# Two DMA queues reordered, more staging buffers, and the expert blocks' token tiles transposed by DMA

## The chip, the cores and the metric

The program runs on all 8 cores of one Trainium2 chip at once, each core with its own share of the tokens and no exchange between them. The metric is the device time of the slowest core in microseconds (us). Cores 0 to 3 form one die, cores 4 to 7 the other. In the profile PE is TensorE, ACT is ScalarE, DVE is VectorE, POOL is GpSimd and SP is SyncE; PEld is TensorE's weight load. SPq and POOLq are the instructions with which SP and POOL start DMAs. The profile calls the SP queue's transfers q1 (hardware_dynamic) and those of POOL q0 (software_dynamic).

## What is computed

`x` is 4 sequences of 4096 tokens with 1024 features, in float32. One transformer layer is computed without a serial dependence between its two halves: `x + attention(layernorm(x)) + experts(layernorm(x))`.

```python
xn = _layernorm(x)
# attention: latent projections, 16 heads of 64 + 32 rotary columns, clip to +-80, causal softmax
c_Q, c_KV = xn @ W_DQ.T, xn @ W_DKV.T
scores = clip(q @ k.T, -80, 80);  weights = softmax(scores / sqrt(96));  attn = (weights @ v) @ W_O.T
# experts: 8 routed, the best 2 of each token, and one shared
gates = sigmoid(xf @ Wg);  vals, idx = top_k(gates, 2);  vals = vals / vals.sum(-1)
shared = silu(xf @ Ws1) * (xf @ Ws3) @ Ws2
routed = sum over the token's 2 experts of  w * ((silu(xf @ We1[e]) * (xf @ We3[e])) @ We2[e])
out = x + attn + (shared + routed) / 3
```

## The kernel before, in words

Two cores share a sequence. Each computes keys and values for all 4096 tokens and everything else for its own 2048 (16 tiles of 128). All engines run programs written out by hand and meet through semaphores. A core's work has these stages.

1. **Normalize, project, gate** (32 tiles). SP loads x, DVE normalizes, PE transposes and projects. SP also stores the own normalized tiles to DRAM (`xn_tok`).
2. **Queries and routing** (L545 to L566). PE makes 16 pieces X of the rotary (`pr`, `ps`) and plain (`pq`) queries. DVE turns a piece into `qr_t` (L756 to L762), and for every four pieces SP stores `qr_t` with four DMAs into `q_all` (L341 to L345). There are two `qr_t` buffers: DVE's pieces 8 to 11 wait for the stores of pieces 0 to 3. Between pieces 11 and 12 DVE computes for each token its two experts' slots, and for each block which expert's weights it needs (`widx`).
3. **Slots.** SP fills the slot table `xn_slot` (5888 rows of DRAM) with zeros from `zrow`, 46 DMAs of 256 KB (L337 to L339); later POOL scatters the own tiles into it, 32 indirect DMAs (L434 to L438), each after a load `sc_x` by SP. POOL also converts the expert weights: `convert` (L424) copies one chunk of 128 x 8192 elements from float32 in DRAM (`d_we`) to bfloat16 in DRAM (`d_wb`), 4 MB read and 2 MB written. An expert has 6 chunks (four with columns of W1 and W3, two with halves of W2); `NCONV` = 5 of them are converted, 40 in all: 4 before the scatter, 36 after it.
4. **Attention** for 8 pairs of heads, 640 units. PE computes scores (L609), ACT their exponential (L1005), DVE the clamp and the mask (L889 to L896), PE the product with the values (L623). Keys and values of the next pair are built by PE and copied by DVE on the way; those of the first pair come before the first unit (L580, L859). ACT begins its units only after all zeros have landed (`s_zero`) and routing is done, because `zrow` lies in the bytes of `pt_buf`.
5. **Output projection** (L636): 32 pieces of 128 x 512. DVE copies each to `yst` (4 buffers, L909), SP stores it to `res_tok` (L358).
6. **Experts**, 19 blocks. Blocks 0 to 14 are routed: even ones have 4 tiles of 128 slots (512 columns, "big"), odd ones 2 tiles ("small"). Blocks 15 to 18 are the shared expert on the 16 own tiles. Per block PE does 16 pairs of up projections (L667, L673), with ACT's silu and DVE's product after them, and two y pieces per tile (L687), which use the two W2 chunks. The weights come through `ring`, 7 buffers of one chunk, which POOL loads in order as soon as PE releases one: a converted chunk by one indirect DMA from `d_wb` (L468), an unconverted one by four from `d_we`, cast on the way (L472), the shared expert's six chunks with a plain casting DMA (L464), once. DVE copies a routed y piece to `yst` (L929) and SP stores it to `y_slot` (L384).

The tokens of a block have to lie with features on partitions (`xT`, two buffers). Before the change SP loads a tile as it is (`xg`, 4 buffers, L376), PE transposes it with 8 matmuls against the identity between two y pieces of the block before (`transposes`, L641 to L649), and ACT copies the result from PSUM (`evict`, L1009 to L1013). A block's first up projection waits for the last of these copies (L657).

In blocks 15 to 18 DVE adds up per tile o the attention part (`rest`), x (`xob`) and the two experts' rows that POOL gathers (`y1b`, `y2b`, L405 to L412), and then the two y pieces; SP stores `rest` as the output (L398). `rest`, `xob`, `y1b`, `y2b` have two buffers each. For tile o + 2 SP waits until output o has landed (L400) and then loads both.

## Time and profile before

| | us |
|---|---|
| median of the runs shown (three: 2627.73, 2639.68, 2849.85) | 2639.68 |
| the profiled execution's own time | 2617.79 |
| its span, on core 1, the slowest | 2616.2 |
| median span of cores 0 to 3 / of cores 4 to 7 | 2608.6 / 2593.0 |
| busy: PE / PEld / ACT / DVE / POOL | 2272.6 / 1182.3 / 969.6 / 957.1 / 218.2 |
| attention units of core 1, first to last exponential | 444.5 to 1129.0 |
| output projection of core 1 | 1132.8 to 1222.6 |
| first up projection / end | 1233.1 / 2616.2 |

The profile is of one execution. All rows below are of core 1 unless they say otherwise. A row of the timeline gives start, duration, engine, line and operation, and in brackets how long the engine was idle before it and what ended that. In the chain of waits (the work that ended last, followed back) "issue" is time in which nothing that the profile shows was waited for.

### The profile page before, as it was taken

Reading aid. Unit: us, or ns where it says so; the run is one execution under the profiler, and the core shown is the slowest. Engines: PE = TensorE matmul, PEld = TensorE weight load, DVE = VectorE, ACT = ScalarE, POOL = GpSimd, SP = SyncE. Lnnn points to the kernel's source line nnn. Section 1 sums busy time; section 2 is a strip of 40 time slices with the busy share of each in tenths; the row PEclk is TensorE's granted clock in tenths of the full one; section 3 lists DMA queues with packets and bytes.
Section 4 is the critical chain, followed back from the end, with each engine's and each line's share of the span. In section 5 each row is a group of like instructions: output and inputs, shape, how many; then the busy total and the mean of one; then the engine's idle time right before and its main releaser. Section 6 shows DMA issues by size and latency. Waiting matters only on the chain.

```text
span 2616.2 us, 37772 instructions; the slowest of 8 cores (2587.0 to 2616.2 us)
## 1 busy us (share of the span) xinstructions
PE 2272.6 (87%) x12944; PEld 1182.3 (45%) x12944; DVE 957.1 (37%) x1905; ACT 969.6 (37%) x1347; POOL 218.2 (8%) x259
## 2 busy tenths in 40 slices
PE   4889053999999989867999999999999999888988
PEld 3555022444444444323464646464646464344443
DVE  4554043666666666522121222122212121133233
ACT  2444021899999999920111111111111111111110
POOL 0000015000000000010010111111111110011010
PEclk9999576999999999988999999999999999999999
DMA  6629948999999998994395959595959599352252
GB/s 160 159 92 192 152 120 183 111 109 112 113 112 111 111 109 105 117 237 173 143 271 191 273 188 277 188 284 180 288 178 289 169 276 180 121 177 82 96 161 97
DMA packets 101798, 437.28 MB, mean 167 GB/s; under 512 B 10208, under 2 KB 34272, under 8 KB 87920
## 3 DMA queue, kind: packets, MB, share of 16 engines
q0 software_dynamic: 32000, 318.95, 60.9%
q1 hardware_dynamic: 68896, 115.37, 13.7%
q8 instruction: 113, 1.85, 0.3%
q14 instruction: 69, 0.57, 0.1%
q10 hardware_dynamic: 720, 0.55, 0.1%
HBM read 503.63 MB, written 149.42 MB: 250 GB/s over the span
## 4 chain that ended last, share of the span: by engine, by line
PE 72%; DMA 7%; SPq 5%; ACT 5%; DVE 5%; issue 4%; another core or an unknown queue 2%; ACTq 0%; DVEq 0%
PE pu L667 17%; PE pu L673 16%; PE py L687 14%; PE ps_s L609 9%; PE ps_at L623 7%; SPq L339 5%; ACT pt_buf L1005 4%; PE ps_b L580 2%; DMA res_tok<-yst 2%; PE ps_m L488 2%; PE ps_s L636 1%; DMA xob<-x_seq 1%; DMA out<-rest 1%; DMA masks<-d_masks 1%
## 5 line engine op out<-in xcount | busy, mean ns | idle before, releaser
L1005 ACT ACTIVATE pt_buf<-ps_s 128x1024 bf16<-128x1024 f32 (+3 forms) x640 | 547.3, 894 | 53.3 <-PE ps_s L609 43.2
L1024 ACT ACTIVATE silu_t<-pu 128x512 bf16<-128x512 f32 (+1 forms) x304 | 157.6, 519 | 940.7 <-PE pu L673 869.0
L667 PE MATMUL pu<-xT,ring 128*128 128x512 bf16 (+1 forms) x2432 | 480.6, 341 | 13.6 <-ACT xT L1012 13.6
L687 PE MATMUL py<-ring,hbuf 128*128 128x512 bf16 x1984 | 452.4, 386 | 37.0 <-DVE rest L943 28.2
L673 PE MATMUL pu<-xT,ring 128*128 128x512 bf16 (+1 forms) x2432 | 480.2, 340 | 0.0
L921 DVE TENSOR_TENSOR hbuf<-silu_t,pu 128x512 bf16<-128x512 bf16 (+1 forms) x304 | 179.1, 589 | 718.1 <-ACT silu_t L1024 715.3
L609 PE MATMUL ps_s<-q_all,k_buf 96*128 96x512 bf16 (+3 forms) x1280 | 340.5, 347 | 69.5 <-ACT pt_buf L1005 62.4
L623 PE MATMUL ps_at<-pt_buf,v_buf 128*128 128x512 bf16 (+3 forms) x1280 | 340.0, 347 | 2.5 <-DVE pt_buf L896 2.0
L667 PEld LDWEIGHTS pu<-xT,ring 128*128 128x128 bf16 x2432 | 237.7, 98 | 206.8 <-issue 16.5
L673 PEld LDWEIGHTS pu<-xT,ring 128*128 128x128 bf16 x2432 | 238.3, 98 | 192.6 <-issue 2.2
L687 PEld LDWEIGHTS py<-ring,hbuf 128*128 128x128 bf16 x1984 | 194.5, 99 | 267.8 <-issue 55.4
L889 DVE TENSOR_SCALAR pt_buf<-pt_buf 128x1024 bf16<-128x1024 bf16 x384 | 160.2, 423 | 189.0 <-ACT pt_buf L1005 187.9
L609 PEld LDWEIGHTS ps_s<-q_all,k_buf 96*128 96x128 bf16 x1280 | 103.1, 97 | 241.3 <-issue 177.8
L929 DVE COPY yst<-py 128x512 f32<-128x512 f32 x92 | 63.7, 692 | 277.3 <-PE py L687 234.2
L1012 ACT COPY xT<-pt 128x1024 bf16<-128x1024 bf16 x62 | 62.7, 1012 | 274.6 <-PE pt L647 266.8
L623 PEld LDWEIGHTS ps_at<-pt_buf,v_buf 128*128 128x128 bf16 x1280 | 112.1, 97 | 86.4 <-issue 10.0
L580 PE MATMUL ps_b<-wuv,c_kv 128*128 128x128 bf16 x1024 | 101.1, 230 | 46.7 <-issue 27.6
L468 POOL DMA_INDIRECT ring<-d_wb,widx x75 | 70.6, 941 | 809.8 <-PE pu L673 608.8
L580 PEld LDWEIGHTS ps_b<-wuv,c_kv 128*128 128x128 bf16 x1024 | 80.8, 103 | 90.6 <-issue 48.8
L896 DVE SCALAR_TENSOR_TENSOR pt_buf<-pt_buf,masks 128x256 bf16<-128x256 bf16 x256 | 102.9, 417 | 17.3 <-ACT pt_buf L1005 17.2
L585 PE MATMUL ps_b<-c_kv,wuk 128*128 128x512 bf16 x256 | 93.1, 379 | 4.0 <-DVE k_buf L864 4.0
L636 PE MATMUL ps_s<-wo_sb,attn 128*128 128x512 bf16 x256 | 66.7, 424 | 25.9 <-DVE yst L909 23.5
(135 smaller groups left out, 1389.8 us busy)
## 6 DMA issues: line engine op xcount, KB each, us to landing
d_wb<-d_we POOLq DMA_DIRECT2D x40, 2048.0 KB, 239.0
y_slot<-yst SPq DMA_DIRECT2D x92, 256.0 KB
x_tile<-x_seq SPq DMA_DIRECT2D x32, 512.0 KB, 4.9
ring<-d_we POOLq DMA_DIRECT2D x6, 2048.0 KB
xn_slot<-zrow SPq DMA_DIRECT2D x46, 256.0 KB, 4.3
xg<-xn_slot SPq DMA_DIRECT2D x46, 256.0 KB, 14.7
res_tok<-yst SPq DMA_DIRECT2D x32, 256.0 KB, 2.4
rest<-res_tok SPq DMA_DIRECT2D x16, 512.0 KB
```

The lines of the kernel that those rows point to most:

```text
L339: eng.dma_start(out=d_xg[128 * i:128 * i + 128, :].rearrange("p (r c) -> p r c", c=256), in_=zrow[:].unsqueeze(1).to_broadcast([128, 4, 25 ...
L580: t = eng.matmul(ps_b[P % 2][:, 128 * part:128 * part + 128], ckv_v[:, kk, 128 * cc:128 * cc + 128], wuv[:, 1024 * kk + 128 * hp:1024 * kk ...
L609: t = eng.matmul(ps_s[par][:, 512 * j:512 * j + w], k_buf[h % 3][0:96, 128 * cc:128 * cc + 128], q_all[0:96, q0:q0 + w], start=True, stop= ...
L623: t = eng.matmul(ps_at[T % 2][:, 512 - w:512], v_buf[hp % 2][:, 192 * cc + 64 * p:192 * cc + 64 * p + 128], pt_buf[V % 4][:, 512 * j:512 * ...
L667: eng.matmul(pu1[U % 2][:, 0:N], w[:, c0:c0 + 128], xT_v[p][:, kk, 0:N], start=(kk == 0), stop=(kk == 7))
L673: t = eng.matmul(pu3[U % 2][:, 0:N], w[:, c0:c0 + 128], xT_v[p][:, kk, 0:N], start=(kk == 0), stop=(kk == 7))
L687: t = eng.matmul(py[Y % 2][:, 0:512], h_v[p][:, kk, 128 * t_:128 * t_ + 128], ring[k % RING][:, 512 * kk:512 * kk + 512], start=(kk == 0), ...
L889: eng.tensor_scalar(out=pt_buf[U % 4][:], in0=pt_buf[U % 4][:], scalar1=EHI, scalar2=ELO, op0=ALU.min, op1=ALU.max).then_inc(s_pt, 1)
L896: eng.scalar_tensor_tensor(out=pv[:, :, 0:128], in0=pv[:, :, 0:128], scalar=ELO, in1=masks[:].rearrange("p (b n) -> p b n", b=2), op0=ALU. ...
L921: eng.tensor_tensor(out=h_v[p][:, m, 0:N], in0=silu_t[U % 2][:, 0:N], in1=pu3[U % 2][:, 0:N], op=ALU.mult).then_inc(s_h, 1)
L1005: eng.activation(out=pt_v[U % 4][:, :, 0:w], in_=ps_s[U % 2][:].rearrange("p (b n) -> p b n", b=2)[:, :, 0:w], func=AF.Exp, scale=SCALE).t ...
L1024: eng.activation(out=silu_t[U % 2][:, 0:N], in_=pu1[U % 2][:, 0:N], func=AF.Silu).then_inc(s_silu, 1)
```

## The change

- Queue order. SP's 46 zero DMAs move behind the 16 stores of `q_all`. POOL starts its first four conversions only after these stores have landed (`s_qrd`). ACT's wait for all zeros stays.
- `NCONV` goes from 5 to 4: 32 chunks are converted (4 before the scatter, 28 after), and of each routed block's six chunks two instead of one come from float32 with four casting DMAs. The host's table `d_route` follows `NCONV`.
- The output projection's pieces go to `ost`, 8 buffers of their own, instead of the 4 of `yst`.
- `rest` has 4 buffers. SP loads `rest` of tile o + 3 right after it starts output o, waiting only for the landing of output o - 1, and `xob` of tile o + 3 after DVE's sum for tile o + 1. `rest` and `xob` have semaphores of their own.
- `xg`, PE's transposes, their PSUM buffers `pt` and ACT's copies go. SP writes `xT` directly from DRAM with `dma_start_transpose`, one per tile (62 in all), as soon as the up projections of the block two before are done.

```diff
-NCONV = 5
+NCONV = 4
...
-    xg = [sb(f"xg{i}", [128, D], BF16, BASE + 77184 + 2048 * i) for i in range(4)]
...
+    ost = [sb(f"ost{i}", [128, 512], F32, BASE + 60800 + 2048 * i) for i in range(8)]
...
 def sync_program(eng):
...
-        eng.wait_ge(s_zrow, 1)
-        for i in range(NSLOT // 128):
-            eng.dma_start(out=d_xg[128 * i:128 * i + 128, :].rearrange("p (r c) -> p r c", c=256),
-                          in_=zrow[:].unsqueeze(1).to_broadcast([128, 4, 256])).then_inc(s_zero, 16)
 
         for m in range(4):
             eng.wait_ge(s_qr, 4 * m + 4)
             for k in range(4):
                 eng.dma_start(out=q_all[64:96, TOK * (4 * m + k):TOK * (4 * m + k) + TOK],
                               in_=qr_t[m % 2][32 * k:32 * k + 32, :]).then_inc(s_qrd[m % 2], 16)
+        eng.wait_ge(s_zrow, 1)
+        for i in range(NSLOT // 128):
+            eng.dma_start(out=d_xg[128 * i:128 * i + 128, :].rearrange("p (r c) -> p r c", c=256),
+                          in_=zrow[:].unsqueeze(1).to_broadcast([128, 4, 256])).then_inc(s_zero, 16)
...
             eng.dma_start(out=d_res[128 * o:128 * o + 128, 512 * dh:512 * dh + 512],
-                          in_=yst[c % 4][:]).then_inc(s_res[c % 4], 16)
+                          in_=ost[c % 8][:]).then_inc(s_res[c % 8], 16)
         def load_rest(o):
-            eng.dma_start(out=rest[o % 2][:], in_=d_res[128 * o:128 * o + 128, :]).then_inc(s_rl[o % 2], 16)
-            eng.dma_start(out=xob[o % 2][:], in_=d_x[256 * o:256 * o + 128, :]).then_inc(s_rl[o % 2], 16)
+            if o >= 4:
+                eng.wait_ge(s_out[o % 4], 16 * (o // 4))
+            eng.dma_start(out=rest[o % 4][:], in_=d_res[128 * o:128 * o + 128, :]).then_inc(s_rl[o % 4], 16)
+            if o >= 2:
+                eng.wait_ge(s_comb, o - 1)
+            eng.dma_start(out=xob[o % 2][:], in_=d_x[256 * o:256 * o + 128, :]).then_inc(s_xo[o % 2], 16)
...
+                if b >= 2:
+                    eng.wait_ge(s_u, 16 * (b - 1))
                 for t in range(nt):
-                    x = TILE0[b] + t
-                    if x >= 4:
-                        eng.wait_ge(s_ft, x - 3)
-                    eng.dma_start(out=xg[x % 4][:],
-                                  in_=table[row0 + 128 * t:row0 + 128 * t + 128, :]).then_inc(s_xg[x % 4], 16)
+                    eng.dma_start_transpose(out=xT_v[b % 2][:, :, 128 * t:128 * t + 128],
+                                            in_=table[row0 + 128 * t:row0 + 128 * t + 128, :]).then_inc(s_xt[b % 2], 16)
...
                     eng.wait_ge(s_fin, o + 1)
-                    eng.dma_start(out=d_out[128 * o:128 * o + 128, :], in_=rest[o % 2][:]).then_inc(s_out[o % 2], 16)
-                    if o + 2 < OWN:
-                        eng.wait_ge(s_out[o % 2], 16 * (o // 2 + 1))
-                        load_rest(o + 2)
+                    eng.dma_start(out=d_out[128 * o:128 * o + 128, :], in_=rest[o % 4][:]).then_inc(s_out[o % 4], 16)
+                    if o + 3 < OWN:
+                        load_rest(o + 3)
...
 def gpsimd_program(eng):
...
+        for i in range(2):
+            eng.wait_ge(s_qrd[i], 128)
         chunks = [(e, c) for c in range(NCONV) for e in range(8)]
         for c in chunks[:4]:
             convert(*c)
...
 def tensor_program(eng):
...
         eng.wait_ge(s_woc, 32)
-        for x in range(TILE0[1]):
-            transposes(x)
         for b in range(NB):
             kind, _, nt, _ = BLOCKS[b]
             N, p = 128 * nt, b % 2
-            eng.wait_ge(s_xt, TILE0[b + 1])
+            eng.wait_ge(s_xt[b % 2], 16 * sum(k[2] for k in BLOCKS[b % 2:b + 1:2]))
...
                 t.then_inc(s_y, 1)
-                if ahead:
-                    transposes(ahead.pop(0))
...
 def vector_program(eng):
...
             eng.wait_ge(s_wo_mm, c + 1)
-            if c >= 4:
-                eng.wait_ge(s_res[c % 4], 16 * (c // 4))
-            eng.tensor_copy(yst[c % 4][:], ps_s[c % 2][:, 0:512]).then_inc(s_woc, 1)
-        for i in range(4):
-            eng.wait_ge(s_res[i], 16 * (OWN // 2))
+            if c >= 8:
+                eng.wait_ge(s_res[c % 8], 16 * (c // 8))
+            eng.tensor_copy(ost[c % 8][:], ps_s[c % 2][:, 0:512]).then_inc(s_woc, 1)
...
 def scalar_program(eng):
...
-        def evict(x, b):
-            t_ = x - TILE0[b]
-            eng.wait_ge(s_ft, x + 1)
-            eng.copy(out=xT_v[b % 2][:, :, 128 * t_:128 * t_ + 128],
-                     in_=pt[x % 2][:].rearrange("p (k n) -> p k n", k=8)).then_inc(s_xt, 1)
-
-        for x in range(TILE0[1]):
-            evict(x, 0)
...
-            if b + 1 < NB:
-                for x in range(TILE0[b + 1], TILE0[b + 2]):
-                    evict(x, b + 1)
```

The order of SP's DMAs shows it at three places. Numbers behind a name are buffers. First, between the last stage-1 store and the scatter's loads, before (`qts` is the second rotary table, `sc_x` a tile to be scattered):

```order
L336 DMA qts<-d_rope_qs 128x2048
L339 DMA xn_slot<-zrow 512x1x256 x46
L345 DMA q_all<-qr_t_145 32x2048 x4
L345 DMA q_all<-qr_t_146 32x2048 x4
L345 DMA q_all<-qr_t_145 32x2048 x4
L345 DMA q_all<-qr_t_146 32x2048 x4
L353 DMA sc_x_50<-xn_tok 128x1024
```

and in the changed kernel:

```order
L335 DMA qts<-d_rope_qs 128x2048
L340 DMA q_all<-qr_t_151 32x2048 x4
L340 DMA q_all<-qr_t_152 32x2048 x4
L340 DMA q_all<-qr_t_151 32x2048 x4
L340 DMA q_all<-qr_t_152 32x2048 x4
L344 DMA xn_slot<-zrow 512x1x256 x46
L352 DMA sc_x_50<-xn_tok 128x1024
```

The 46 zero DMAs have changed places with the 16 query stores, and are now right ahead of the scatter's loads. Second, SP around the y stores of block 1 (the four of `y_slot`), before:

```order
L376 DMA xg_107<-xn_slot 128x1024
L376 DMA xg_108<-xn_slot 128x1024
L376 DMA xg_105<-xn_slot 128x1024
L376 DMA xg_106<-xn_slot 128x1024
L384 DMA y_slot<-yst_122 128x512
L384 DMA y_slot<-yst_123 128x512
L384 DMA y_slot<-yst_124 128x512
L384 DMA y_slot<-yst_125 128x512
```

and in the changed kernel:

```order
L378 DMA_TRANSPOSE xT_99<-xn_slot 128x8x128 x4
L386 DMA y_slot<-yst_118 128x512
L386 DMA y_slot<-yst_119 128x512
L386 DMA y_slot<-yst_120 128x512
L386 DMA y_slot<-yst_121 128x512
```

Block 2's tiles are in the same place of the queue as before, as four transposing DMAs that write `xT` itself. Third, SP at the first two outputs, in block 15, before:

```order
L361 DMA rest_126<-res_tok 128x1024
L362 DMA xob_118<-x_seq 128x1024
L361 DMA rest_127<-res_tok 128x1024
L362 DMA xob_119<-x_seq 128x1024
L398 DMA out<-rest_126 128x1024
L361 DMA rest_126<-res_tok 128x1024
L362 DMA xob_118<-x_seq 128x1024
```

and in the changed kernel:

```order
L362 DMA rest_130<-res_tok 128x1024
L365 DMA xob_114<-x_seq 128x1024
L362 DMA rest_131<-res_tok 128x1024
L365 DMA xob_115<-x_seq 128x1024
L362 DMA rest_132<-res_tok 128x1024
L365 DMA xob_114<-x_seq 128x1024
L400 DMA out<-rest_130 128x1024
L362 DMA rest_133<-res_tok 128x1024
```

After the first output `rest_126` was reloaded at once, the buffer that the output had just been started from; now `rest_133` is loaded, which is free.

## Rows read from the trace of the kernel before

**Rows 1.** The page's first line.
```profile
span 2616.2 us, 37772 instructions; the slowest of 8 cores (2587.0 to 2616.2 us)
```

**Rows 2.** Waits from 130 to 360 us: engine, line, waited for, total, times, longest.
```profile
PE pr L547 <- DVE qr_t L762: 71.0, 2, 69.1
```

**Rows 3.** Timeline of SP's DMA issues, at the zeros.
```profile
209.31 6.25 SPq L339 DMA_DIRECT2D xn_slot<-zrow  x7
...
224.90 62.26 SPq L339 DMA_DIRECT2D xn_slot<-zrow  x1
...
313.62 16.09 SPq L339 DMA_DIRECT2D xn_slot<-zrow  x17
```

**Rows 4.** A piece of the chain of waits (start, duration): the last query store lands.
```profile
372.17 4.59 DMA q_all<-qr_t
```

**Rows 5.** POOL's timeline: the first conversions, and those behind the scatter.
```profile
224.57 1.50 POOL L426 DMA_DIRECT2D d_wb<-d_we  x3
...
423.11 15.96 POOL L426 DMA_DIRECT2D d_wb<-d_we  x32
```

**Rows 6.** DVE's timeline on core 1 while POOL scatters.
```profile
413.98 0.69 DVE L859 CAST v_buf<-ps_b 128x512 bf16<-128x512 f32 x1 [27.93 <-remote]
425.76 1.29 DVE L859 CAST v_buf<-ps_b 128x512 bf16<-128x512 f32 x2 [11.09 <-remote]
```

**Rows 7.** One line's instructions: the exponentials of core 1, then core 4, first to last.
```profile
L1005 ACT ACTIVATE pt_buf<-ps_s x640: 378/1018/1025, 444.5 to 1129.0; 128x1024 bf16<-128x1024 f32 x160
...
L1005 ACT ACTIVATE pt_buf<-ps_s x640: 378/1018/1025, 403.6 to 1089.0; 128x1024 bf16<-128x1024 f32 x160
```

**Rows 8.** The same view: the scatter's DMAs of core 4.
```profile
L437 POOL DMA_INDIRECT xn_slot<-sc_x,slot_i x32: 954/960/1071, 377.5 to 421.8; - x32
```

**Rows 9.** The same view: the output projection on core 1, then core 4.
```profile
L636 PE MATMUL ps_s<-wo_sb,attn x256: 376/379/634, 1132.8 to 1222.6; 128*128 128x512 bf16 x128
...
L636 PE MATMUL ps_s<-wo_sb,attn x256: 376/379/634, 1092.9 to 1212.2; 128*128 128x512 bf16 x128
```

**Rows 10.** Timeline: POOL's first ring load; PE's last 18 output pieces; first up projection.
```profile
1129.66 1.19 POOL L468 DMA_INDIRECT ring<-d_wb,widx  x1 [87.00 <-PE ps_s L609]
...
1190.06 32.93 PE L636 MATMUL ps_s<-wo_sb,attn 128*128 128x512 bf16 x144 [1.99 <-DVE yst L909]
...
1233.07 3.57 PE L667 MATMUL pu<-xT,ring 128*128 128x512 bf16 x8 [1.35 <-ACT xT L1012]
```

**Rows 11.** PE's timeline at the end of block 1 and the start of block 2.
```profile
1358.90 0.61 PE L647 MATMUL pt<-ident_bf,xg 128*128 128x128 bf16 x8
1359.35 3.62 PE L687 MATMUL py<-ring,hbuf 128*128 128x512 bf16 x16
...
1364.87 1.89 PE L667 MATMUL pu<-xT,ring 128*128 128x512 bf16 x8 [1.46 <-ACT xT L1012]
```

**Rows 12.** Stretches: length, busy PE, PEld, DVE, ACT, POOL, then PEclk, DMA share, GB/s.
```profile
1252.00:1259.00 7.00, 7.00 (x34) 3.14 (x32) 1.37 (x2) 1.19 (x2) 0.00 (x0) 1.00 0.80 302
1308.00:1320.00 12.00, 12.00 (x58) 5.54 (x57) 2.08 (x3) 0.00 (x0) 2.83 (x3) 1.00 0.93 176
...
1291.34:1420.28 128.94, 127.48 (x754) 71.57 (x752) 26.04 (x44) 21.77 (x38) 16.93 (x18) 1.00 0.77 233
```

**Rows 13.** DMA view, 1290 to 1425 us: issues, KB each, median us to landing.
```profile
xg<-xn_slot SPq DMA_DIRECT2D x6, 256.0 KB, 14.2
```

**Rows 14.** Pieces of the chain of waits in blocks 14 and 15.
```profile
2204.60 25.69 DMA y_slot<-yst
...
2292.22 3.45 PE py L687 x16
...
2308.05 8.84 DMA xob<-x_seq
2322.09 9.84 PE py L687 x32
```

**Rows 15.** Waits from 2237 us to the end.
```profile
PE py L687 <- DVE rest L943: 28.2, 4, 7.4
```

More of the change, by code:

```diff
@@ L231, in build_program @@
     py = [pst(f"py{i}", [128, 512], F32, es_ps) for i in range(2)]
-    pt = [pst(f"pt{i}", [128, 1024], BF16, es_ps) for i in range(2)]
     es_ps.close()
@@ L305, in build_program @@
     s_woc = sem("s_woc")
-    s_ft = sem("s_ft")
-    s_xt = sem("s_xt")
     s_u = sem("s_u")
@@ L475, in gpsimd_program @@
             eng.wait_ge(s_yst[i], 16 * (YUNIT0[NROUTED] // 4))
+        for i in range(8):
+            eng.wait_ge(s_res[i], 16 * (OWN // 4))
         for o in range(OWN):
```

50 lines of the change are left out of this document (22 added, 28 removed).

## The prediction

> **What bounds the kernel now.** I read the page first, then the spans of the cores, the waits and the timelines of the queues where PE stands still, and last the stretches of the expert blocks. The reader is to see five places.
>
> The profiled execution has a span of 2616.2 us on core 1 [rows 1]. *Queries:* PE waits 69.1 us for DVE [rows 2]; DVE waits for query stores that stand behind the zeros in SP's queue. The zeros went at 7 in 6.25 us until POOL's first conversions began at 224.57; then one issue took 62.26 us, and the flow came back at 313.62, 17 in 16.09 us [rows 3, 5]. So four conversions hold SP's queue for 89 us. *Before attention:* on core 1 DVE stood 27.93 and 11.09 us with its keys and values while POOL scattered [rows 6]. Core 4 had no such hold: its exponentials start at 403.6, core 1's at 444.5, and both take about 685 us [rows 7], although core 4's scatter (377.5 to 421.8) ran into its attention [rows 8]. *Output projection:* 89.8 us on core 1, 119.3 on core 4 [rows 9]. Its last 18 pieces, at 32.93 us, took 1.83 each [rows 10]; 32 at that pace are 59. The rest is waiting for `yst`, whose stores share the DMA engines with conversions (until 1129.66, when the first ring load starts) and seven ring loads. *Routed blocks:* PE is busy 127.48 of 128.94 us in a pair of a big and a small block, at full clock, with the DMA engines at 0.77 [rows 12]; only fewer PE instructions can help here. *Shared blocks:* four stalls of 28.2 us in all for `rest` [rows 15], behind an output store and the load that waits for it [rows 14].
>
> **The change, part by part**, on core 1, against the profiled execution's 2617.8 us.
>
> *Zeros and conversions.* The 69.1 us go [rows 2]: the last query store, landed at 376.8 [rows 4], now lands near 307. But ACT still waits for all zeros. They start near 303 and the four conversions near 307, the same meeting as before, only earlier in the zeros' course: 4 or 5 are through, some 3 get through in the 89 us, and the other 38 take 35 us at 0.93 each [rows 3]. With a landing like the query store's 4.6 us that gives 436, and the first exponential at 437 instead of 444.5: **-8**. The 69 us have become a wait of ACT for zeros. On core 4 the same arithmetic is +33.
>
> *The scatter* now runs beside the first units of attention. If POOL holds DVE on cores 0 to 3 as it did (39.0 us, [rows 6]), the hold, which before lay ahead of 444.5 and is paid for in that number, is new time in attention. Bounds: 0, as on core 4 [rows 7, 8], and 39. Units run a little ahead of DVE, so I take **+35**: the row is of the same core and the same 32 DMAs.
> The Trainium skill, *SBUF — State Buffer*, section "Who interferes with whom", says that only instructions using the pair of ports that DVE and GpSimd share can block each other, for one instruction at a time. By that rule this term would be near 0; core 1's 27.93 us disagrees, core 4's agrees.
>
> *Fewer conversions.* 36 took from 423.11 to 1129.66 [rows 5, 10], 19.6 us each. Now the scatter starts near 436 and ends near 480; 28 end near 1029. Attention ends near 437 + 685 + 35 = 1157. Their end is covered by attention with more than 120 us to spare, so five of seven chunks are in the ring beforehand. In the output projection the loads left are one converted (0.80 x 7 = 5.6 us of all engines) and one unconverted chunk (0.93 x 12 = 11.2, [rows 12]). With 8 buffers that hold 14 us of pieces, PE runs at its pace: 59 for 89.8, **-31** (core 4: -60). At worst half of the excess stays, -15.
>
> *Start of the blocks.* From the last output piece to the first up projection 10.1 us passed [rows 10], loading, four transposes and copies. Now four transposing DMAs issued at the same moment: **0**; between -4 and +10, since no row shows one. A plain tile took 14.2 us to land among ring loads [rows 13], and here the engines are nearly free.
> By *DMA: Bandwidth & Descriptors*, section "Latency and other measured facts", in the Trainium skill, a DMA transpose moves 261 GB/s, so a 256 KB tile would be about 1.0 us (an estimate from the page); no row here shows it.
>
> *Routed blocks.* A tile's transposes take PE 1359.35 - 1358.90 = 0.45 us, and a big block starts 1.46 us late for ACT's copy [rows 11]. In the 14 changes from block 0 to block 14 that is 42 x 0.45 + 7 x 1.46 = 29: **-29**, if tiles and weights come in time. Tiles: a big block's four are issued at the start of the small block. At 3.45 us for 16 matmuls of full width [rows 14] its 512 up projections of half width take 55 / 2 = 27.6 us and its 4 y pieces 13.8, together 41; the landing of 14.2 [rows 13] fits nearly three times. Weights: a pair's DMA engines are busy 0.77 x 128.94 = 99 us; two chunks now unconverted add 2 x (11.2 - 5.6) = 11: 110 of 124.8, a share of 0.88. Seven buffers carry more than a block's use. Cost 0, but the cover is thin: if it is gone, each microsecond missing is paid on PE, seven times.
>
> *Block 14* keeps its 25.69 us wait for `y_slot` stores beside the shared expert's loads [rows 14]; only four transposes go: **-2**.
>
> *Shared blocks.* The 28.2 us go [rows 15], as does the slow clock after each stall (9.84 instead of 6.9 us for two pieces [rows 14], four times: 11.8), and 12 x 0.45 = 5.4 of transposes: 45. What is late next is the gather: two tiles are 13.8 us of PE, and gather, landing and DVE's sum come near that. I leave 2 us per block: **-37**; at worst, if `xob` at 8.84 stays late, -20.
>
> ACT's 62 copies cost nothing on the path besides the 1.46. The sum is -8 + 35 - 31 + 0 - 29 - 2 - 37 = -72, 2546 in the profiled execution's measure. On cores 4 to 7, of 2593.0 in the median, it is lower: 2593 + 33 - 60 - 68 = 2498. The runs shown stand 10 and 22 us above the profiled one (one stands 232 above, and I do not count on that); I add 9: **2555 us**.
>
> **The rivals.**
> *A, no hold of DVE in attention.* For it: core 4's first units ran beside its scatter and attention took no longer there [rows 7, 8]. Against: all that is seen of cores 0 to 3. Then 2555 - 35 = 2520. The Trainium skill's page *SBUF — State Buffer*, cited above, would lead to this time.
> *B, the DMA engines bound the routed pairs.* For it: 0.88 by sum and 0.77 before. Against: seven buffers. There are 14.8 us to spare per pair, for six tiles; from 2.5 us more of all engines per transposed tile than a plain one the pair becomes longer, at 4 us by 9 us, seven times 65: 2620, range 2580 to 2670.
> *C, slower: transposes starve behind the ring loads.* In rows 3 the zeros, in short pieces, all but stood still beside the long pieces of the conversions. If a transposing DMA is cut into short pieces too, a big block's four need more than the small block's 41 us, SP's y stores wait behind them, and PE stands until the ring is full and the queue is empty. From three times the 14.2 us it decides; at 20 us per big block it is 7 x 20 = 140, the edge of slower, at 38 us 266: 2555 + 266 = 2820. Against: these are ring pieces, not conversions, and plain tiles pass them.
> The Trainium skill, *DMA: Bandwidth & Descriptors*, "Queues, rings and completion order", says that an engine takes turns between queues, a packet each; with several pieces in a packet that would make C unlikely. Rows 3 do not show several going through per turn.
> *D, the zeros aren't held.* Then all land by 350 and attention starts 86 us sooner: 2469. Only the head start of 26 us was different before, so little speaks for it.
>
> **How the numbers follow.** Forecast 0.43 (its own range 2530 to 2580), A 0.23, B 0.15, C 0.13, D 0.06. A measurement of this kernel tells about 2% from no change: 2587 and 2692. Forecast, A and D are faster, and a part of B; B mostly the same; C slower. Faster 0.73, same 0.15, slower 0.12. Leaving out C, D and B's upper end, the range is 2495 to 2640.
>
> **What the profile after would show.** PE's query stage without the long idle; SP's zeros from about 303, one issue of tens of us, ACT's first exponential near 437 with a wait of about 100 us; on cores 0 to 3 DVE idle for tens of us within the first 50 us of attention (A: not). POOL's first ring load before attention ends; the output projection 57 to 65 us long. A pair of blocks 124 to 126 us, no wait of PE for `xT` or `ring` (B: for `ring`, DMA share at 1; C: for `xT` at the big blocks). Blocks 15 to 18 at 83 to 86 us each. I am wrong if the first exponential is far from 437 on any core, or if transposes take longer to land than 41 us.

## The result, and the profile after

The changed kernel took 3050.84 us in the median of four runs (3035.61 to 3120.64), the kernel before beside it 2633.7 (2616.97 to 2849.85). The ratio is 1.159, with a 95% interval of 1.149 to 1.169. The forecast was 2555 us in a range of 2495 to 2640. It was wrong by 496 us, and in sign. In some runs of every kernel one die shows a lower granted clock and takes longer; ratios leave these runs out, medians do not, and a run without it is called undisturbed below.

The page of the changed kernel, its slowest core 0, answers to [rows 1]. In the strips, a digit or number is a fortieth of the span, 75.9 us. A row of a queue gives its packets, MB and share of the time of all 16 engines; the second q1 is of the kernel before.

```profile
span 3034.1 us, 36566 instructions; the slowest of 8 cores (2868.1 to 3034.1 us)
PE   4888218999899886890946949595592880799999
PEclk9999659999999998995978979797796895899999
GB/s 158 148 79 53 120 277 134 112 110 111 111 111 13 36 112 268 134 181 128 138 143 164 215 162 169 200 157 182 112 164 109 158 135 139 121 160 139 153 144 86
q1 hardware_dynamic: 125440, 115.37, 26.0%
q1 hardware_dynamic: 68896, 115.37, 13.7%
L661 PE MATMUL pu<-xT,ring 128*128 128x512 bf16 (+1 forms) x2432 | 495.1, 348 | 439.8 <-DMA xT<-xn_slot 393.3
```

In the second half PE's nines are broken up by fours and fives. The group's idle time is what to read: of 439.8 us, 393.3 ended when a transposing load into `xT` landed. The queue of SP's DMAs (q1) has 125440 packets where it had 68896, for the same 115.37 MB, and takes 26.0% of 3034 us where it took 13.7% of 2616. The waits of PE on that core (total, times, longest):

```profile
PE pu L661 <- DMA xT<-xn_slot: 393.3, 8, 97.2
PE pu L661 <- issue: 46.5, 2, 38.4
PE pu L667 <- issue: 38.3, 1, 38.3
PE py L680 <- DVE rest L933: 12.0, 3, 5.9
```

The eight waits for `xT` are 49 us each on average; the first of them is the start of block 0 (10.3), the seven later ones are 55 each. The two rows that end in "issue" are another cost: 85 us in three stands. The longest of them, in block 3 (start, duration, idle before), and the queue of instructions in the stretch 1580:1586:

```profile
1547.13 0.60 PE L661 MATMUL pu<-xT,ring 128*128 128x256 bf16 x4
1586.17 1.04 PE L661 MATMUL pu<-xT,ring 128*128 128x256 bf16 x4 [38.44 <-issue]
q8 instruction: 1, 0.02, 1.1%
```

PE stopped in the middle of eight matmuls, where the kernel has no wait, and went on 2.4 us after that one packet of 16 KB of instructions had started. In the expert blocks of all eight cores there are 25 such stands of over 2 us, 48 to 85 us a core, and each ended 2.3 to 2.6 us after the start of a packet of this queue. The kernel before has none there, nor have runs 1, 5 to 9 and 12 to 17; runs 2 to 4 have them. So it seems that PE's own program came late too; this is inferred from the times, and no run was made for it.

The timeline of SP's DMA issues, blocks 0 to 5 (start, duration, line, count), answers to [rows 11, 12]:

```profile
1226.72 8.46 SPq L378 DMA_TRANSPOSE xT<-xn_slot  x6
1297.54 24.55 SPq L386 DMA_DIRECT2D y_slot<-yst  x8
1322.18 101.91 SPq L378 DMA_TRANSPOSE xT<-xn_slot  x4
1424.19 9.83 SPq L386 DMA_DIRECT2D y_slot<-yst  x4
1434.12 6.41 SPq L378 DMA_TRANSPOSE xT<-xn_slot  x2
...
1524.19 84.39 SPq L378 DMA_TRANSPOSE xT<-xn_slot  x4
```

Six tiles were issued in 8.46 us ahead of block 0. The four of block 2 held SP for 101.91 us while the ring loads of the small block ran beside them (run 13 shows that these are the reason); the four y stores stood behind. Over all cores and the seven later big blocks the four took 17 to 113 us, 84 in the median. What the DMA queues did in the stretch 1326:1442, and PE in it (busy time, the clock, the DMA share and GB/s at the end of the row):

```profile
q0 software_dynamic: 1884, 14.64, 61.9%
q1 hardware_dynamic: 7099, 2.95, 56.0%
1360.00:1438.00 78.00, 2.59 (x13) 0.98 (x10) 0.70 (x2) 0.00 (x0) 1.89 (x2) 0.54 1.22 123
```

The engines are full (1.22; a share above 1 means that packets' times overlap) and move 123 GB/s. SP's queue, with a sixth of the bytes, takes nearly as much engine time as the ring's (q0): 0.560 x 16 x 116 / 7099 = 0.146 us a piece. Of the 7099, 6 x 1024 = 6144 are the pieces of six tiles, of 256 bytes; the rest are mostly y stores. PE's clock falls to 0.54 of full speed, close to the lower of its two levels (1.2 GHz), while it stands. A pair of a big and a small block took 128 to 132 us before and takes 125 to 235 now, by the first silu of each big block on all eight cores.

Outside the routed blocks, the first and last exponentials on core 0 and on core 4, and the output projection on core 0:

```profile
L995 ACT ACTIVATE pt_buf<-ps_s x640: 377/1019/1025, 419.2 to 1137.1; 128x1024 bf16<-128x1024 f32 x160
L995 ACT ACTIVATE pt_buf<-ps_s x640: 378/1018/1025, 423.6 to 1108.8; 128x1024 bf16<-128x1024 f32 x160
L641 PE MATMUL ps_s<-wo_sb,attn x256: 376/379/634, 1140.9 to 1224.8; 128*128 128x512 bf16 x128
```

Attention starts near 420 on both, lasts 718 us on core 0 and 685 on core 4 (before: 685 on both, [rows 7]). The output projection takes 84 us, 86 on core 4, where 59 were forecast. POOL's issues on core 0 say why:

```profile
1048.20 0.55 POOL L446 DMA_DIRECT2D wo_sb<-woT  x1 [573.24 <-PE ps_b L590]
1048.73 2.08 POOL L427 DMA_DIRECT2D d_wb<-d_we  x4
1132.87 1.01 POOL L471 DMA_INDIRECT ring<-d_wb,widx  x1 [82.05 <-PE ps_s L614]
```

The last four conversions are written behind POOL's wait for the place of W_O, which PE gives free at 1048 however few conversions there are. They keep the ring from starting until 1132.87. (The row names PE as what ended that wait; the kernel's own wait there is for the last conversion, and in run 8, without the four behind it, the ring starts at once.) The kernel before had them in the same place, behind W_O's load at 1040.04:

```profile
1040.58 2.08 POOL L426 DMA_DIRECT2D d_wb<-d_we  x4
```

### The profile page after: what moved, and what is told of

It is laid out like the page before. It is cut to its first block, busy times and chain, and to the rows that moved or that the text cites. A ratio compares the mean times of both kernels' runs of the same rounds, so it can differ in the third digit from the quotient of the medians.

```text
span 3034.1 us, 36566 instructions; the slowest of 8 cores (2868.1 to 3034.1 us)
## 1 busy us (share of the span) xinstructions
PE 2249.6 (74%) x12448; PEld 1153.6 (38%) x12448; DVE 958.1 (32%) x1905; ACT 907.4 (30%) x1285; POOL 256.6 (8%) x296
## 3 DMA queue, kind: packets, MB, share of 16 engines
q1 hardware_dynamic: 125440, 115.37, 26.0%
## 4 chain that ended last, share of the span: by engine, by line
PE 60%; another core or an unknown queue 11%; SPq 7%; issue 7%; DMA 6%; ACT 4%; DVE 4%; ACTq 0%; DVEq 0%; POOL 0%; POOLq 0%
PE pu L661 14%; PE pu L667 13%; PE py L680 11%; PE ps_s L614 7%; PE ps_at L628 6%; ACT pt_buf L995 4%; SPq L344 4%; SPq L378 3%; DMA xT<-xn_slot 2%; PE ps_m L493 2%; DMA res_tok<-ost 2%; PE ps_b L585 1%; DMA y2b<-y_slot,slot_i 1%; PE ps_s L641 1%
## 5 line engine op out<-in xcount | busy, mean ns | idle before, releaser
L661 PE MATMUL pu<-xT,ring 128*128 128x512 bf16 (+1 forms) x2432 | 495.1, 348 | 439.8 <-DMA xT<-xn_slot 393.3
L667 PE MATMUL pu<-xT,ring 128*128 128x512 bf16 (+1 forms) x2432 | 485.0, 343 | 38.3 <-issue 38.3
L680 PE MATMUL py<-ring,hbuf 128*128 128x512 bf16 x1984 | 436.3, 382 | 12.1 <-DVE rest L933 12.0
L475 POOL DMA_INDIRECT ring<-d_we,widx x120 | 113.0, 942 | 332.3 <-PE pu L667 223.8
L471 POOL DMA_INDIRECT ring<-d_wb,widx x60 | 56.7, 944 | 945.3 <-PE pu L667 764.5
L885 DVE TENSOR_SCALAR pt_buf<-pt_buf 128x768 bf16<-128x768 bf16 (+2 forms) x192 | 55.5, 289 | 146.8 <-ACT pt_buf L995 125.6
```

The costliest lines, as they stand in the source:

```text
L475: eng.indirect_dma_start(out=ring[k % RING][:, 2048 * i:2048 * i + 2048], out_offset=None, in_=d_we, in_offset=rows, element_offset=2048 * ...
L661: eng.matmul(pu1[U % 2][:, 0:N], w[:, c0:c0 + 128], xT_v[p][:, kk, 0:N], start=(kk == 0), stop=(kk == 7))
L667: t = eng.matmul(pu3[U % 2][:, 0:N], w[:, c0:c0 + 128], xT_v[p][:, kk, 0:N], start=(kk == 0), stop=(kk == 7))
L680: t = eng.matmul(py[Y % 2][:, 0:512], h_v[p][:, kk, 128 * t_:128 * t_ + 128], ring[k % RING][:, 512 * kk:512 * kk + 512], start=(kk == 0), ...
```

## The experiments

Fifteen kernels (the numbers 10 and 11 are not used). The kernel before was run beside each; ratios are to it. **T** is my theory: the transposing loads cost the time, by what happens between them and the ring loads.

**1. The transposes back on PE and ScalarE**, all other parts of the change kept:

```
-  eng.dma_start_transpose(out=xT_v[b % 2][...], in_=table[...])
+  eng.dma_start(out=xg[x % 4][:], in_=table[...])   # and transposes(x) on PE, evict(x, b) on ScalarE
```

> The changed kernel, but the token tiles come as before: a plain load to xg, eight transposes on PE, one copy on ScalarE. Theory T (the transposing loads cost the time: in the small blocks they and the ring loads hold each other up, and PE waits 49 us per big block for xT, 393 us on core 0): the wait for xT goes, and what is left of the change is the hold of DVE in attention on cores 0 to 3 (+33), the earlier first exponential (-20) and the output projection (-6): 2560 to 2660 us, about 2630. Rival N (the third f32 chunk of every expert, which NCONV = 4 leaves to the ring, fills the DMA engines, and whatever is loaded beside it comes late): 2800 us or more, with PE waiting for ring chunks or for xg in the big blocks.

Measured: 2620.95 us, ratio 0.998 (0.995 to 1.001). T is met, N is not: all the loss is in the transposing loads, and all the rest of the change is worth nothing on the slowest core. PE waited 10.2 us for ScalarE's copies into `xT` on core 7; a pair took 128 to 132 us.

**2. Only the transposing loads**, in the kernel before (the reverse edit, NCONV = 5).

> The kernel before with one change: the token tiles come transposed by DMA, issued as in the changed kernel. NCONV stays 5. Theory T: the whole of the loss, about +400 us, so 2950 to 3100 us, and a wait of PE for xT of 40 us or more in each of the eight big routed blocks. Rival N: with one f32 chunk of six instead of two the ring leaves room, and the time is 2650 to 2800 us. Rival O (the other repairs made the loss): 2550 to 2650 us.

Measured: 3087.58 us, ratio 1.174 (1.166 to 1.181), with 334.6 us of waiting for `xT` on core 0. This part alone makes the loss. T's 40 us or more in each big block held on average (334.6 over eight), with 70.2 as the longest.

**3. `NCONV = 5` in the changed kernel.**

> The changed kernel with NCONV = 5: one f32 chunk of six is left to the ring per expert, not two, and eight more conversions run in attention. Theory T: the number of 256-byte pieces stays, the ring has a seventh less to read: 2950 to 3060 us, the wait for xT is at least 300 of its 393 us. Rival N: 2650 to 2800 us.

Measured: 3129.86 us in the median; the one undisturbed run took 3078.55, above the upper end of T and far from rival N. The wait for `xT` was 333.6 us on core 2, as T wanted, but 171 to 282 on the other cores of its die, and 251.4 on core 6, the slowest, with 97.5 more for `yst`, whose stores stand in the same queue.

**4. A third `xT` buffer**, loads asked for a block earlier:

```
-  if b >= 2: eng.wait_ge(s_u, 16 * (b - 1))       # then the loads of block b
+  if a >= 3: eng.wait_ge(s_u, 16 * (a - 2))       # a = b + 1; xT_v[a % 3]
```

> The changed kernel with a third xT buffer, so that the transposing loads of a block are issued one block earlier; same loads, same bytes, same pieces. Theory T (the transposing loads are slow but there is DMA time for them once they start earlier): a big block's tiles have about 70 us more to land in; the wait of PE for xT falls from 393 us to under 120 us, and the time is 2680 to 2850 us. Rival X (in the small blocks the sum of transposing loads and ring loads is more than the DMA engines can do, so an earlier issue only moves the wait to the ring chunks): 2920 to 3050 us, with PE waiting for ring loads instead.

Measured: 2942.03 us in the median; the undisturbed runs took 2904.45 and 2905.16. That is between the ranges, 15 us under X's and 54 over T's, and T was wrong that an earlier start is enough. The waits of PE on core 2:

```profile
PE py L682 <- DVE yst L920: 207.8, 5, 63.5
PE py L682 <- DMA ring<-d_we,widx: 43.3, 2, 31.0
PE pu L663 <- DMA xT<-xn_slot: 10.5, 1, 10.5
```

The wait for `xT` is gone and another has its place: SP stands in its transposing loads, its y stores come late, and PE waits for `yst`. The chain of waits of this kernel has SP's L380, the transposing loads, as 24.8% of the span. X foresaw waits for the ring; that is the smaller row.

**5. Plain loads in runs of 256 bytes** in the place of the transposing ones, and **6. in runs of 2 KB for the big blocks:**

```
-  eng.dma_start_transpose(out=xT_v[b % 2][:, :, 128 * t:128 * t + 128], in_=tile)
+  eng.dma_start(out=xT_v[b % 2][:, :, 128 * t:128 * t + 128], in_=tile.rearrange("p (k n) -> p k n", k=8))
+  eng.dma_start(out=xT[b % 2][:, 1024 * t:1024 * t + 1024], in_=tile)      # run 6, nt == 4
```

> The changed kernel with each transposing load replaced by a plain load of the same tile into the same buffer at the same place in SP's program, written in runs of 256 bytes (8 per row, 1024 per tile, as many pieces as the transposing load left in the trace). It leaves out that the tiles are transposed. Theory P (the number of 256-byte pieces is the cost, whatever does them): the wait for xT stays above 250 us and the time is 2900 to 3150 us. Rival Q (it is the transposing that is slow beside other loads, not the size of the pieces): the wait for xT is under 60 us and the time 2560 to 2680 us.

> As the run before, but the tiles of the big blocks are loaded in runs of 2 KB (128 per tile); those of the small blocks stay in runs of 256 bytes. It leaves out that the tiles are transposed. Theory P: the big blocks' tiles, whose wait is the cost, now land within 15 to 40 us as the 2 KB rows of the kernel before did: 2560 to 2700 us. Theory Q: the same. Rival R (any load at this place of the queue is late, because two xT buffers let it start only after block b - 2's up projections): 2800 us or more.

Measured: 2790.91 us (ratio 1.057, 1.050 to 1.064) and 2595.64 us (0.985, 0.977 to 0.992). Neither P nor Q holds alone, and rival R falls. By the ratios, times 2630, the size of the big blocks' pieces costs (1.057 - 0.985) = 190 us, and that the pieces are transposed a further (1.159 - 1.057) = 268; PE's stands for its program are within the 268, since run 5 has none. In run 5 PE waited 227.3 us for `xT` on core 0, 28 a block. Its queues in the stretch 1316:1376, to be set beside those of the changed kernel above, and SP's issue of the four tiles in run 5 and in run 6:

```profile
q0 software_dynamic: 1750, 12.70, 82.8%
q1 hardware_dynamic: 6816, 2.63, 17.7%
xT<-xn_slot SPq DMA_DIRECT2D x4, 256.0 KB, 28.3
1303.18 63.61 SPq L378 DMA_DIRECT2D xT<-xn_slot  x4
1303.41 1.94 SPq L379 DMA_DIRECT2D xT<-xn_slot  x4
```

Here a piece takes 0.177 x 16 x 60 / 6816 = 0.025 us, a sixth of the transposed one, and the ring gets 82.8% of the engines. (Both figures are means with the y stores in them; the 256-byte pieces alone take 0.156 and 0.020.) A load lands 28.3 us after its issue, which is no later than the 32.9 of run 6. The difference is in SP: it is through with four tiles of 2 KB rows in 1.94 us and stands 63.61 us in four of 256-byte runs (63 to 71 on all cores), so the last tile is asked for too late. For 6816 packets of SP's queue 1750 of the ring's went, 3.9 to one.

**7. No conversion ahead of the scatter** (on the kernel of run 1):

```
-  for c in chunks[:4]: convert(*c)      # with its wait for the query stores
   eng.wait_ge(s_zero, 16 * (NSLOT // 128))
   ... scatter ...
-  for c in chunks[4:-4]: convert(*c)
+  for c in chunks[0:-4]: convert(*c)
```

> The kernel with the transposes back on PE and ScalarE, and one change of order more: no conversion runs before the scatter, all 32 come behind it. Theory Z (the four early conversions hold the zeros, and with them the first exponential): the 46 zeros take 45 to 60 us instead of 115, the first exponential is at 345 to 365 us instead of 421, and since the conversions have slack until W_O's place is free, all of it stays: 2540 to 2580 us. Rival: the four conversions come back at the end of attention, the ring starts later, and the output projection gives the gain back: 2600 to 2630 us.

Measured: 2547.34 us, as Z said; ratio 0.966 (0.960 to 0.972) where run 1 had 0.998. That is 83 us by the ratios and 68 by the undisturbed runs' own medians (2615.1 and 2547.3), since the two ran on different chips. The timeline of SP on core 5:

```profile
245.56 53.72 SPq L344 DMA_DIRECT2D q_all<-qr_t  x16
299.38 42.94 SPq L348 DMA_DIRECT2D xn_slot<-zrow  x46
```

The 46 zeros take 42.94 us; in the changed kernel they took 115.23. The first exponential is at 347.3, not at the 421.8 of the same core in run 1.

**8. The last four conversions ahead of the wait for W_O's place** (on run 1):

```
-  for c in chunks[4:-4]: convert(*c)
+  for c in chunks[4:]: convert(*c)
   eng.wait_ge(s_kv_mm, 128)
   eng.dma_start(out=wo_sb[:], in_=d_wo).then_inc(s_wo, 16)
-  for c in chunks[-4:]: convert(*c)
```

> The kernel with the transposes back on PE and ScalarE, and the last four conversions issued ahead of POOL's wait for W_O's place instead of behind it. Theory W (these four, which can start only near 1040 us and take some 90 us, are why the ring starts at 1110 to 1133 us and why the output projection takes 84 us and not 59): the first ring load comes before attention ends, the output projection takes 58 to 70 us, and the time falls by 15 to 30 us to 2590 to 2610 us. Rival V (the output projection is held by its own stores of 256 KB, 0.5 KB wide per row half, or by DVE's copies): it stays at 80 us or more, 2610 to 2630 us.

Measured: 2595.08 us, ratio 0.985 (0.978 to 0.992): 34 us less than run 1 by the ratios, 21 by the undisturbed medians. W is met. POOL's first ring load follows W_O's at once (core 5, the slowest), and the output projection on core 0 takes 58.0 us:

```profile
1056.71 0.54 POOL L451 DMA_DIRECT2D wo_sb<-woT  x1 [578.59 <-PE ps_b L593]
1057.53 1.00 POOL L474 DMA_INDIRECT ring<-d_wb,widx  x1 [0.27 <-issue]
...
L644 PE MATMUL ps_s<-wo_sb,attn x256: 376/379/379, 1112.9 to 1170.9; 128*128 128x512 bf16 x128
```

**9. Both orders together, transposes on PE.**

> Transposes on PE and ScalarE, no conversion ahead of the scatter, and all conversions ahead of the wait for W_O's place: both changes of order together. If they are independent (74 and 26 us, each alone), 2500 to 2535 us. Rival: with 32 conversions behind the scatter and attention ending some 70 us sooner, the conversions end after attention and hold the ring: 2540 to 2570 us.

Measured: 2529.74 us (undisturbed runs 2513.89 and 2529.74), against 2617.38 for the kernel before on the same chip, where run 7's ratio would give 2528. The forecast range is met and the rival is not, but the runs don't settle whether both gains add; the traces of the slower die's cores show 71 us from the last exponential to the first up projection (core 0), and 107 in run 7 (core 4).

**12. Transposing loads asked for a stretch earlier, and 13. the same with one ring load held.** Both have the two orders of run 9, and DMA transposes. Run 12 has SP's order changed, run 13 two lines more on POOL, which works in order, so that all its loads behind the held one wait too:

```
   # 12: in SP's turn for block b, ahead of the y stores of block b - 1, two xT buffers as before
-  loads of block b,     after wait_ge(s_u, 16 * (b - 1))
+  loads of block b + 1, after wait_ge(s_u, 16 * b)
   # 13: POOL, ahead of the ring load that the end of block pb's up projections releases
+  if pc == 3:
+      eng.wait_ge(s_xt[pb % 2], 16 * sum(k_[2] for k_ in BLOCKS[pb % 2:pb + 3:2]))
```

> Transposing loads as in the changed kernel, with both changes of order of the conversions (worth 100 us on the PE version), and one more: SP issues a block's transposing loads as soon as the up projections of the block two before it have ended, ahead of that block's y stores, instead of behind them. So the loads get the time of the y projections of a block besides. Theory T2 (the loads' time is taken by the ring's packets and by slow transposing pieces beside them, whenever they start): 2750 to 2900 us, with waits for xT or, behind the loads in SP's queue, for yst. Rival L (only the late start made PE wait): 2500 to 2600 us.

> As the run before, and POOL issues the ring load that the end of a block's up projections releases only after the transposing loads issued at the same moment have landed; so no more than one or two ring loads stand beside them. Theory T2: transposing pieces are cheap when no ring load runs beside them (six tiles landed in 8.6 us at the start of block 0), the hold is 10 to 30 us, the DMA engines have 28 us to spare in a pair of blocks: a pair takes 124 to 132 us, the whole 2480 to 2560 us. Rival H (the held ring loads come late themselves): pairs of 135 us or more with PE waiting for ring, 2580 us or more. Rival U (the transposing pieces are slow for another reason): 2700 us or more.

Measured: 2732.52 us (ratio 1.044, 1.036 to 1.051; undisturbed runs 2708.99 to 2742.75), a little under T2's range and far over L's, and 2516.06 us (undisturbed runs 2502.16 and 2510.57), as T2 said. One edit, 216 us: this is the cause by itself, with the loads, their bytes and their pieces the same. SP's issues for blocks 2 and 3, in run 12 on core 0:

```profile
1191.97 34.42 SPq L380 DMA_TRANSPOSE xT<-xn_slot  x4
1226.48 26.88 SPq L388 DMA_DIRECT2D y_slot<-yst  x8
1280.13 5.04 SPq L380 DMA_TRANSPOSE xT<-xn_slot  x2
```

and in run 13 on core 1, with what POOL waited there in all:

```profile
1208.73 5.51 SPq L380 DMA_TRANSPOSE xT<-xn_slot  x4
1214.35 23.18 SPq L388 DMA_DIRECT2D y_slot<-yst  x8
1264.30 10.47 SPq L380 DMA_TRANSPOSE xT<-xn_slot  x2
...
POOL ring L474 <- DMA xT<-xn_slot: 278.4, 13, 23.9
```

Four tiles take 5.51 us for 34.42; over all cores and later big blocks it is 5 to 8 us in run 13 and 10 to 55 in run 12. POOL waits 21 us at each of 13 blocks, which costs PE little or nothing. In run 12 PE waited 235.2 us for `yst`, 8 times, on core 0. A pair takes 148 to 164 us there on core 0; in run 13 it takes 123.4 to 124.6 on cores 4 and 7 (up to 131.5 on core 1), PE busy throughout, as on core 4:

```profile
1200.00:1324.00 124.00, 124.00 (x703) 68.56 (x701) 25.56 (x44) 15.68 (x32) 22.30 (x24) 1.00 0.97 241
```

**14. Transposes by DMA in blocks 16 to 18 alone** (on run 9).

> The kernel of the first of these four runs, with the tiles of the last three shared blocks, where no ring load runs, transposed by DMA. Theory T: these blocks take 83 to 86 us, as in the changed kernel (83 to 90), instead of 84 to 94: 10 to 25 us less than the first of these runs. Rival: the y stores and output stores stand behind the transposing loads in SP's queue and give it back: within 5 us of the first.

Measured: 2512.54 us, ratio 0.958 (0.954 to 0.963). On core 1 blocks 15 to 17 take 84, 87 and 89 us; in run 9 they take 85, 94 and 93. The traces show 12 us, within what T said; the medians cannot tell them from nothing.

**15. As 13, with the shared blocks' loads late again.**

```
-  for a in ([0, 1] if b == 0 else [b + 1]):
+  for a in ([0, 1] if b == 0 else [b + 1] if b < 14 else [b] if b > 14 else []):
```

POOL's hold moves with it: none at block 13, and for block 15 at the first of the shared expert's ring loads.

> The kernel with early transposing loads and a held ring load (2516 us), but the shared blocks' tiles are asked for behind the y and output stores again, as in the changed kernel; for block 15 the first ring load of the shared expert in block 14 is held. Theory: in the run before, the shared blocks took 89 to 98 us because SP stood in their transposing loads with the y and output stores behind them; now 83 to 90, and pairs of routed blocks stay at 124: 2470 to 2500 us. Rival: block 15 waits for its tiles or for its weights (129 us for block 14 on two cores of the changed kernel), 2510 us or more.

Measured: 2506.68 us (undisturbed 2505.93 and 2507.42), between the two expectations. The pairs stay (123 to 131), but on core 1 blocks 15 to 17 still take 94, 90 and 90 us with 21.7 us of waits for `rest` and `yst`; the place of their loads explains only a part. Run 15 has the lowest median, 2506.68 against 2620.02 for the kernel before, and is not to be told from run 14.

**16. The changed kernel with the edits of 12 and 13 and nothing else.**

> The changed kernel with two edits only: transposing loads asked for one stretch earlier, and the ring load released at that moment held until they have landed. Theory: this takes back the whole of what the transposing loads cost, and leaves what the other parts of the change do; the forecast of the whole change without rival C was 2555 us, and with first exponentials at 420 and an output projection of 84 us it is 2600 to 2635 us, about 425 us under the changed kernel. Rival: without the two changes of order of the conversions the ring starts late and the hold makes it later: 2640 us or more.

Measured: 2693.18 us in the median; the two undisturbed runs took 2598.97 and 2616.66, where the theory had 2600 to 2635. So the two edits take back some 430 us in the changed kernel itself, down to the time of the kernel before.

**17. The scatter in the middle of attention** (on run 9):

```
+  for c in chunks[:8]: convert(*c)
+  eng.wait_ge(s_qk, 256)
   ... scatter ...
```

> The kernel with transposes on PE and both changes of order (2530 us), with eight conversions and then a wait for the 256th pair of scores ahead of the scatter, so that the 32 indirect stores run some 270 us later, in the middle of attention. Theory G (it is POOL's scatter that holds DVE on one die): on one die the exponentials still take some 720 us, on the other 685, and the gaps of DVE of some us each move with the scatter to about 620 us. Rival A (it is the start of attention, where keys and values of the first heads are still built): the gaps stay near 350 to 420 us.

Measured: 2613.83 us in one run. It is slower than run 9 because the last 24 conversions and W_O's load come behind the scatter: the output projection starts at 1147.9 on core 0, not 1073.7. DVE in the stretch 600:680, where POOL now scatters, its first group on core 0 and on core 4 (count, busy, mean ns, idle before), and one instruction of core 0:

```profile
L895 DVE TENSOR_SCALAR pt_buf<-pt_buf 128x1024 bf16<-128x1024 bf16 x27 | 11.3, 425 | 24.5 <-ACT pt_buf L1010 17.1 <-issue 7.3
L895 DVE TENSOR_SCALAR pt_buf<-pt_buf 128x1024 bf16<-128x1024 bf16 x44 | 19.0, 440 | 19.6 <-ACT pt_buf L1010 19.6
643.05 0.29 DVE L900 TENSOR_SCALAR pt_buf<-pt_buf 128x512 bf16<-128x512 bf16 x1 [7.55 <-issue]
```

Core 0 got through 27 of these where core 4 got through 44, and where core 0 itself got through 48 in run 9, whose scatter is over by then. While POOL scattered, DVE stood idle for 3 to 14 us at a time on cores 0 to 3; on cores 4 to 7 no stand was over 3 us. The exponentials of core 0 took 348.8 to 1069.3, 720.5 us; those of core 4 686.6. So the hold goes with the scatter (theory G), on one die.

## Why the prediction was wrong, by its steps

**Routed blocks: the step that failed**, and the sum with it. "Tiles" took the 14.2 us landing of a plain tile as the price of a transposed one, and put 41 us of cover beside it. The row was of the wrong kind of load. A plain tile goes in rows of 2 KB (run 6); four in 256-byte runs already hold SP for 64 us, longer than the small block's 41 (run 5), and four transposed tiles held it for 84 us in the median. The result is **rival C** in the main: the place, the y stores behind and the empty queue are as it says. It was given 0.13 with "these are ring pieces, not conversions, and plain tiles pass them", though rows 3 had short pieces starving beside long ones. Its size was short too: 38 us in each of seven big blocks, where core 0 waited 55. And it knew one cost, turns; the other, that transposing pieces take six times as long beside the ring and slow the ring with them, is 268 of 458 us by the ratios. What neither the sum nor a rival had is PE's 85 us without its own program. On core 0 the two, 383 and 85 us, are 468 of the 488 by which the profiled execution (3034) exceeds the sum in its measure (2546).

The gain of the same step was right: 124.8 us a pair was forecast, and runs 13, 15 and 16 show 123.4 to 124.6 on cores 4 and 7. **B**, the DMA engines as the bound, was not met where transposes ran by themselves: 0.97 in a pair of 124 us, PE never idle. In the changed kernel its condition was met. SP's queue took 0.260 x 3034 - 0.137 x 2616 = 430 us more of all engines, 6.9 for each of 62 tiles, where B needed 2.5. So the 268 us may be as much B's as C's; no run separates the two.

**Fewer conversions, output projection: failed.** I let 28 conversions run without a break to 1029. Four of them cannot start before W_O's place is free, so the ring starts near 1110 (core 4) to 1133 (core 0), however few the others are; the trace of the kernel before has them there already. The 59 us themselves held: 58.0 in run 8. Of the -31 on core 1 only 3 came (89.8 to 87.2), of the -60 on core 4 33 (119.3 to 86.2). Fewer conversions gave nothing on the slowest core. They do start the blocks sooner than five for each expert would: run 3 starts its first up projection at 1249 to 1259 us on cores 0 to 3, run 1 at 1205 to 1217.

**Zeros:** the meeting with the four conversions was right, the first exponential too late by 13 to 19 us (418 to 424 for 437): 46 zeros took 115 us. Rival **D** was not what happened, but run 7, which takes the conversions away, has its first exponential at 347 to 353 us, where D would have had about 351.

**The hold of DVE:** +35 forecast, +33 measured on core 0 (718 against 685 us), +39 on core 1, and rival A falls. That it was the die of the forecast was luck: the die is not fixed. It was cores 0 to 3 in the changed kernel and in all of runs 9 to 17, and cores 4 to 7 in runs 1 and 3 to 8 (in run 1, 722.8 us on core 4 and 684.1 on core 0); run 2, on a chip whose held die is cores 4 to 7, scatters ahead of their first exponential and has 685 on both. Runs 1 to 4, 5 to 8, 9 to 14 and 15 to 17 each shared a chip, and the kernel before, run beside them, has its longer spans on the same die each time (cores 4 to 7 against 0 to 3: 2609 and 2598 us in the median with runs 1 to 4, 2597 and 2611 with runs 9 to 14). So, as far as four chips show it, the held die goes by the chip, not by the kernel. The other die has some 35 us to spare, in which a gain is not seen.

The Trainium skill, *SBUF — State Buffer*, "Who interferes with whom", lets these engines block each other for one instruction at a time. On core 4 the trace agrees, with no stand over 3 us. On core 0 of run 17 it does not: POOL starts one of its DMAs every 1.3 us, and DVE stood 7.55 us before one instruction, as long as six of POOL's.

**Start of the blocks** at 0 was near: 10.6 us from the last output matmul to the first up projection on core 0, and 8.46 us for six tiles.

**Block 14** at -2: it depends on what its ring does. Its length was 83 us on five cores of the changed kernel, 127 and 129 on cores 7 and 1 and 173 on core 3, against 96 to 99 before. On the three long ones PE waited for `yst` there, 15 to 57 us. None of this was foreseen.

**Shared blocks:** -37 forecast over four. On core 1 the first three took 84, 88 and 88 us against 95, 93 and 94: -23. The waits for `rest` fell from 28.2 to 8.9 us, not to 0. In run 1, with the same buffers but transposes on PE, only the first became shorter (85, 95, 95): waits of 16.8 us for the tiles to transpose took the place of those for `rest`.

Without C, the sum would have been too low still: run 16, the nearest that was run to the change without it, stands 44 to 62 us above 2555. The output projection explains 25 of it. The rest is within the shared blocks and the spread of the runs, and I have not divided it.

## What to carry to other kernels

Before a load is moved to another kind of DMA, ask in what pieces it goes, what else is on the same engines at that moment, and how long the engine that issues it stands with its other work behind; a landing measured for long rows says nothing on this. If small pieces must go beside big loads, hold one big load until they have landed: 21 us of waiting at each of 13 blocks, on an issuing engine that had time, bought 216 us here. And in a queue written out by hand, the end of a series of loads is set by the last wait in it, not by their number.

## What the hardware showed that was not expected

- A transposing load of 256 KB is 1024 pieces of 256 bytes. By itself it issues in 1.4 us (four in 5.51), beside ring loads in 25 on average in the longest row above (four in 101.91), 21 in the median of all. SP's packets take 0.146 us beside the ring, with plain pieces of the same size 0.025 in the same place. The Trainium skill, *DMA: Bandwidth & Descriptors*, "Latency and other measured facts", has 261 GB/s for a DMA transpose, measured on one kernel, which is about 1.0 us a tile by an estimate from the page; run 13 comes near it with 1.4 us, the changed kernel does not.
- The Trainium skill, *DMA: Bandwidth & Descriptors*, "Queues, rings and completion order", has an engine take turns between queues, a packet each. The 3.9 pieces to a ring packet in run 5, and 3.8 in the changed kernel, are in keeping with several per turn, though counts over a stretch do not show the turns themselves; it was not enough to keep the pieces from starving.
- The ring is slowed by transposes: 14.64 MB at 61.9% of the engines over 116 us, where run 5 has 12.70 MB at 82.8% over 60 us. That is 4.9 us of all engines a MB against 3.9, with ring packets of much the same mean size (7.8 and 7.3 KB).
- Beside transposes PE stood 48 to 85 us a core in the middle of its work, and each time went on 2.3 to 2.6 us after a packet of the queue of instructions had started. What else uses the DMA engines can be late with the loads.
- Whether the other cores' transposes lengthen a core's pieces was not tried. The pairs of the changed kernel vary from 125 to 235 us in one run without another cause that I can see.
